# Layer 3 of a recommendation kernel: Gram columns as weights in four column groups, W2 moving, in two chunks

### What does this kernel compute?

```python
e = stack([tbl_f[ids[:, f]] for f in range(64)], axis=1)      # (512, 64, 16)
x = e
outs = []
for W, b in ((W0, b0), (W1, b1), (W2, b2)):                   # 128 channels each
    z = einsum('bhd,bfd->bhfd', x, e).reshape(B, h * 64, 16)
    x = einsum('oc,bcd->bod', W, z) + b[None, :, None]
    outs.append(x.sum(axis=2))
h = concatenate(outs + [dense_ctx], axis=1)                   # 3 * 128 + 16
h = maximum(h @ W_top1 + b_top1, 0)                           # 512
h = maximum(h @ W_top2 + b_top2, 0)                           # 256
y = h @ W_top3
```

### What was edited?

`layer3_chunk(c)` takes 32 batch rows. For each field the 128x32 slice of `gram` now stands in the array, in the column group `f % 4`, and the 128x128 slice of W2 moves; the output of group j lies on partitions 32j to 32j+31 of the bank `acc`, so that 16 fields add up in each group. ACT (chunk 0) or DVE (chunk 1) copies the four partial sums to SBUF, and `fold_chunk(c)` adds and turns them with one matmul against a stacked identity, a new small input. Chunk 0 stands ahead of the last tile's `gram_of`; eight idle matmuls become two, and they write another bank.

```diff
+COL_GROUPS = 4
+CHUNK_B = P // COL_GROUPS
+CHUNKS = CORE_B // CHUNK_B
...
+        part_sb = sb("part_sb", [P, CHUNKS, HID])
+        fold_sb = sb("fold_sb", [P, CHUNK_B])
...
+        part_ps = [acc[:, c * HID:(c + 1) * HID] for c in range(CHUNKS)]
+        idle_ps = y[(TILES * QUADS + TOP1 // P) % Y_BANKS][:, 0:P]
+        sum3_ps = acc[:, CHUNKS * HID:CHUNKS * HID + CORE_B]
...
+            dve.wait_ge(part_done[1], 1)
+            dve.tensor_copy(part_sb[:, 1, :], part_ps[1]).then_inc(part_taken[1], 1)
...
             take_gram(TILES - 2)
+            act.wait_ge(part_done[0], 1)
+            act.activation(part_sb[:, 0, :], part_ps[0], ACT.Copy).then_inc(part_taken[0], 1)
             take_gram(TILES - 1, (0,))
 
             act.wait_ge(layer3_done, 1)
             act.wait_ge(bias_sums_ready, 1)
-            act.activation(sum3[:, :], acc[:, 0:CORE_B], ACT.Identity, bias=bias_sums[:, 2:3]).then_inc(sum3_ready, 1)
-
-            act.wait_ge(top_in, 7 * 16)
+            act.activation(sum3[:, :], sum3_ps, ACT.Identity, bias=bias_sums[:, 2:3]).then_inc(sum3_ready, 1)
+
+            act.wait_ge(top_in, 8 * 16)
...
             def keep_busy(count):
 
                 for n in range(count):
-                    pe.matmul(acc[:, 0:P], sel_sb[:, 0, 0:P], sel_sb[:, 0, 0:P], start=True, stop=True)
+                    pe.matmul(idle_ps, sel_sb[:, 0, 0:P], sel_sb[:, 0, 0:P], start=True, stop=True)
...
+            def layer3_chunk(c):
+
+                rows = slice(c * CHUNK_B, (c + 1) * CHUNK_B)
+                for f in range(FIELDS):
+                    w2_f = w2_early[:, f, :] if f < FIELDS // 2 else w2_late[:, f - FIELDS // 2, :]
+                    j = f % COL_GROUPS
+                    mm = pe.matmul(part_ps[c][j * CHUNK_B:(j + 1) * CHUNK_B, :], gram[:, f, rows], w2_f,
+                                   start=f < COL_GROUPS, stop=f >= FIELDS - COL_GROUPS)
+                mm.then_inc(part_done[c], 1)
+
+            def fold_chunk(c):
+
+                return pe.matmul(sum3_ps[:, c * CHUNK_B:(c + 1) * CHUNK_B], part_sb[:, c, :], fold_sb[:, :],
+                                 start=True, stop=True)
 
...
             gram_of(TILES - 2)
 
-            pe.wait_ge(top_in, 7 * 16)
+            pe.wait_ge(top_in, 8 * 16)
             pe.wait_ge(sum1_ready, 1)
             pe.wait_ge(sum1_taken, len(BATCHES))
             for m in range(TOP1 // P):
@@ -730,19 +761,21 @@
                 outs = slice(m * P, (m + 1) * P)
                 pe.matmul(top1_ps[m], wt1d_sb[:, outs], dense_sb[:, :], start=True, stop=False)
                 pe.matmul(top1_ps[m], wt1_sb[:, 0, outs], sum1[:, :], start=False, stop=False)
-            keep_busy(4)
-            gram_of(TILES - 1)
-            keep_busy(4)
             pe.wait_ge(w2_early_in, 16)
             pe.wait_ge(w2_late_in, 16)
+            pe.wait_ge(gram_ready, ROW_GROUPS * TILES // CHUNKS)
+            layer3_chunk(0)
+            gram_of(TILES - 1)
+            pe.wait_ge(part_taken[0], 1)
+            fold_chunk(0)
+            keep_busy(2)
             pe.wait_ge(gram_ready, ROW_GROUPS * TILES)
-            for f in range(FIELDS):
-                w2_f = w2_early[:, f, :] if f < FIELDS // 2 else w2_late[:, f - FIELDS // 2, :]
-                mm = pe.matmul(acc[:, 0:CORE_B], w2_f, gram[:, f, :], start=f == 0, stop=f == FIELDS - 1)
-            mm.then_inc(layer3_done, 1)
+            layer3_chunk(1)
 
             for m in range(TOP1 // P):
                 pe.matmul(top1_ps[m], wt1_sb[:, 1, m * P:(m + 1) * P], gram[:, FIELDS, :], start=False, stop=False)
+            pe.wait_ge(part_taken[1], 1)
+            fold_chunk(1).then_inc(layer3_done, 1)
             pe.wait_ge(sum3_ready, 1)
             for m in range(TOP1 // P):
                 pe.matmul(top1_ps[m], wt1_sb[:, 2, m * P:(m + 1) * P], sum3[:, :],
@@ -801,6 +834,7 @@
         "bt1": a["b_top1"].reshape(TOP1 // P, P).T, "wt2": a["W_top2"].reshape(TOP1 // P, P, TOP2).transpose(1, 0, 2),
         "bt2": a["b_top2"].reshape(TOP2 // P, P).T, "wt3": a["W_top3"].reshape(TOP2 // P, P).T,
...
+        "fold": (np.arange(P)[:, None] % CHUNK_B == np.arange(CHUNK_B)[None, :]).astype(np.float32),
```

More of the change, by code:

```diff
@@ L106, in adds_before, with build @@
     return owned("A", tile, 0) + tile
-def build(nc, ids, tables, dense, w0a, w0b, w0sq, w1, w2, bias, bias1, wt1, wt1d, bt1, wt2, bt2, wt3, sel, mask, out):
+def build(nc, ids, tables, dense, w0a, w0b, w0sq, w1, w2, bias, bias1, wt1, wt1d, bt1, wt2, bt2, wt3, sel, mask, fold, out):
     x0_scratch = nc.dram_tensor("x0_scratch", (SEL_W, ROWS), F32, kind="Internal").ap()
@@ L210, in build @@
         bias_sums_ready, layer3_done, sum3_ready = sem("bias_sums_ready"), sem("layer3_done"), sem("sum3_ready")
+        part_done, part_taken = [sem(f"part_done_{c}") for c in range(CHUNKS)], [sem(f"part_taken_{c}") for c in range(CHUNKS)]
         top1_done, top2_done, top3_done = sem("top1_done"), sem("top2_done"), sem("top3_done")
@@ L273, in _ @@
             sp.dma_start(w2_early[:], w2[:, 0:FIELDS // 2, :]).then_inc(w2_early_in, 16)
-            for t, s in ((dense_sb, dense), (bt1_sb, bt1), (bt2_sb, bt2), (wt3_sb, wt3)):
+            for t, s in ((dense_sb, dense), (bt1_sb, bt1), (bt2_sb, bt2), (wt3_sb, wt3), (fold_sb, fold)):
                 sp.dma_start(t[:], s).then_inc(top_in, 16)
```

### What did one profiled run look like?

How to read it: one execution, slowest core, us unless ns; L and a number is a source line. 1 busy time by engine, 2 the same in 40 slices (tenths; PEclk the granted TensorE clock), 3 DMA queues, 4 the chain that set the end, 5 groups by cost and what they waited for, 6 DMA issues and landing times.

```text
span 195.4 us, 2732 instructions; the slowest of 8 cores (184.5 to 195.4 us)
## 1 busy us (share of the span) xinstructions
PE 173.8 (89%) x840; PEld 140.1 (72%) x840; DVE 122.3 (63%) x350; ACT 84.7 (43%) x264; POOL 129.9 (66%) x113
## 2 busy tenths in 40 slices
PE   0959599786809999999999999999999999999995
PEld 0539497564607887788788687788678788789995
DVE  1150548799609586888985887898578698910001
ACT  2001428693402043685834477652568786210002
POOL 2777077779999564899999999589279889500000
PEclk9995569999995899999999999999999999969999
DMA  5968957725996047600314400000196000000000
GB/s 57 242 206 171 292 138 116 287 48 84 102 225 242 5 109 74 78 2 5 3 16 148 95 0 2 0 3 2 44 384 277 3 0 0 0 3 3 0 0 0
DMA packets 10592, 16.94 MB, mean 87 GB/s; under 512 B 2434, under 2 KB 8514, under 8 KB 10322
## 3 DMA queue, kind: packets, MB, share of 16 engines
q1 hardware_dynamic: 9554, 16.52, 33.1%
q0 software_dynamic: 1024, 0.26, 2.5%
HBM read 16.09 MB, written 0.69 MB: 86 GB/s over the span
## 4 chain that ended last, share of the span: by engine, by line
PE 71%; DMA 16%; POOL 5%; ACT 2%; another core or an unknown queue 2%; issue 1%; SPq 1%; DVE 1%
PE y L671 14%; PE y L675 13%; PE y L672 13%; PE acc L640 11%; DMA pair<-x_scratch 7%; PE acc L741 7%; DMA emb<-in_tables,rows 6%; POOL emb L293 3%; PE gram_ps L688 3%; PE y L607 2%; POOL w_lo L301 2%; PE acc L659 2%; ACT w_hi L508 1%; DMA x_scratch<-emb 1%
## 5 line engine op out<-in xcount | busy, mean ns | idle before, releaser
L447 DVE SCALAR_TENSOR_TENSOR acc_v<-y,x0t,acc_v 128x128 f32<-128x128 f32 x264 | 72.7, 341 | 14.8 <-PE y L675 14.7
L548 ACT ACTIVATE prod<-y,x0t 128x128 f32<-128x128 f32 x216 | 61.5, 370 | 43.8 <-PE y L675 39.5
L340 POOL TENSOR_TENSOR acc_p<-acc_p,prod 128x512 f32<-128x512 f32 x38 | 50.4, 1327 | 15.1 <-ACT prod L548 11.5
L671 PE MATMUL y<-w_hi,x_hi 128*128 128x512 f32 x128 | 54.4, 425 | 2.2 <-DVE w_lo L395 1.8
L675 PE MATMUL y<-w_hi,x_lo 128*128 128x512 f32 x128 | 50.8, 397 | 0.0
L672 PE MATMUL y<-w_lo,x_hi 128*128 128x512 f32 x128 | 50.7, 396 | 0.0
L293 POOL DMA_INDIRECT emb<-in_tables,rows x32 | 34.9, 1089 | 10.3 <-issue 4.7
L640 PE MATMUL acc<-z,w_sb 128*128 128x256 f32 (+1 forms) x160 | 34.9, 372 | 3.5 <-DVE z L414 3.5
L640 PEld LDWEIGHTS acc<-z,w_sb 128*128 128x128 f32 x160 | 29.3, 218 | 7.8 <-issue 3.2
L671 PEld LDWEIGHTS y<-w_hi,x_hi 128*128 128x128 f32 x128 | 24.3, 190 | 10.8 <-issue 5.4
L675 PEld LDWEIGHTS y<-w_hi,x_lo 128*128 128x128 f32 x128 | 24.2, 189 | 5.7
(11 more groups left out here) (71 smaller groups left out, 135.1 us busy)
## 6 DMA issues: line engine op xcount, KB each, us to landing
w_whole<-in_w SPq DMA_DIRECT2D x8, 512.0 KB, 5.2
w_early<-in_w SPq DMA_DIRECT2D x1, 2048.0 KB, 19.0
z<-in_w SPq DMA_DIRECT2D x1, 2048.0 KB, 7.9
xs<-x_scratch SPq DMA_DIRECT2D x3, 512.0 KB, 7.1
pair<-x_scratch SPq DMA_DIRECT2D x6, 256.0 KB, 9.1
w_sb<-in_w0a SPq DMA_DIRECT2D x2, 512.0 KB
gram<-in_w0b SPq DMA_DIRECT2D x2, 512.0 KB
xs<-in_wt SPq DMA_DIRECT2D x1, 768.0 KB, 9.1
```

Source lines behind the costliest of these rows:

```text
L340: pool.tensor_tensor(acc_p[:], sum_of, prod[:, (first + a) % PRODS], ALU.add).then_inc(added, 1)
L447: op = dve.scalar_tensor_tensor(acc_v[:, par, k, :], y_f, x0t[:, T, f:f + 1], bias1_rows[:, :] if first else acc_v[:, par, k, :], ALU.mult ...
L548: op = act.activation(prod[:, mine % PRODS, k, :], y[n % Y_BANKS][:, k * HID:(k + 1) * HID], ACT.Copy, scale=x0t[:, T, f:f + 1])
L671: pe.matmul(bank[:, :], x1_hi[:, cols], w1_hi[:, w], start=True, stop=False)
```

### How long did it take before?

| | us |
|---|---|
| Median of 3 runs | 198.21 |
| Span of the profiled execution (slowest core, core 5) | 195.4 |
| Spans of the eight cores in it | 184.5 to 195.4 |
| PE busy / weight loads busy | 173.8 / 140.1 |
| DVE, ACT, POOL busy | 122.3, 84.7, 129.9 |
| Layer 3's share of the chain of waits (L741) | 7% |
| Last x2t of the last tile written by DVE (L488), start and length | 170.45, 0.29 |
| ScalarE's bias step of layer 3 (L591), length | 0.31 |
| Gram matmuls of tile 6 (L688, x4) in the chain of waits, at 167.32 | 0.64 |
| Copy of the last Gram matrices (L556, L492), length | 0.61, 0.60 |

### What was expected?

TensorE's own order was taken to set the end: 9.0 + 3.0 + 0.3 + 1.6 = 13.9 us against 19.4, a gain of 5.5, taken as 4.9. Forecast 193.3 us, range 189.3 to 199.0.

### Did it help?

The kernel now needs 3.0% less time.

The changed kernel took 191.43 us, the median of 4 runs (190.18 to 191.91), against 198.48 for the kernel before in the same comparison (197.02 to 199.3): a ratio of 0.970 with a 95% interval of 0.963 to 0.978. It is faster.

What follows compares the result with a forecast made beforehand.

Steps and rivals of the forecast that it cites:

- The price of a pass alone: In layer 3, one pass with 128 moving columns should take 0.108 us by itself, 27.6 us for all 256 in sequence.
- the overlap off the row groups: In layer 3, four column groups run at once as row groups do: 0.035 us a pass, 9.0 us in all.
- the stretch around layer 3: From first idle matmul to last products of the tower's first layer: 13.9 us in place of 19.4.
- The first chunk's loss to the lower clock: At layer 3's first chunk, the clock falls to 0.5 just as it would run, costing about 1.6 us more.
- the 3.0 and 0.3 assumed: Around layer 3: 3.0 us for Gram, copy, pooled products, fold and bias step; 0.3 for changes of the array's layout.
- The last allowance: On the whole gain: 5.5 us lowered to 4.9, as layer 3's first chunk may go less evenly.
- The rival of no overlap between groups: In layer 3, 27.6 us in place of 9.0, kernel about 211 us; slower by over 1% had chance 0.22 overall.
- The rival in between: In layer 3, a matmul's two passes hold up the next group: 0.054 us a pass, kernel near 198; no separate chance.

### Why the prediction came out right, and which terms were off

- **The main cause is that four column groups of the array work at once.** Layer 3 took 14.24 us before, in 128 passes of 0.111 us. It now has twice as many passes, but in four groups a pass costs 0.028 us, and the two chunks take 2 x 3.63 = 7.26 us at full clock. With all passes put into one group, and weights, moving data and chunks left as they are, a chunk took 14.09 us and the kernel 211.7. The price of a pass was 0.110 us in one group, 7.14 / 128 = 0.056 in two and 0.028 in four. Each group also has partitions of its own in the output bank, so the runs do not separate the array's share in this from the bank's.
- **The price of a pass alone, estimated at 0.108 us from passes over 256 columns, was right** (0.110 in one column group). With 128 moving columns it is not set by the weight load: 32 columns of weights or 64 make no difference. The same 0.11 us was paid before with 128 columns of weights and only 64 moving. The Trainium skill, "TensorE: Matmul & The Clock Gate", section "LDWEIGHTS (loading the stationary operand)", gives the number of weight columns divided by 1.2, in ns, which would be 107 ns for 128 columns; the 111 ns before fit a layer bound by its weight loads. That goes for full clock: at a granted clock of 0.50 the same pass took 27.54 / 128 = 0.215 us. The trace before also has narrow weights with 64 moving columns, in the last matmul of the tower:

```profile
193.29 0.27 PE L759 MATMUL acc<-h,wt_sb 128*1 128x64 f32 x2 [0.17 <-DVE h L501]
```

  These are two passes with one column of weights. Each record lasts 218 ns, and both together 0.27 us, so the second starts 0.05 us behind the first, half of the 0.11. A fixed price of 0.11 us for every pass in one group is thus unlikely, though two passes are no stream. By this reading, exchanging the operands turned a layer bound by its weight loads into one bound by moving columns, at the same 14.1 us, and so opened it to column groups.
- **Reading the overlap off the row groups was right, its efficiency was mis-sized.** Two Gram passes, which use the two halves of the array's rows, started together in the trace before and lasted 483 ns each, and the column groups also work at once. The lengths prove nothing by themselves, as a pass of layer 3 shows 273 ns at any price. The prediction took 0.035 us a pass to leave room for weight loads, 9.0 us in all; measured were 0.028 and 7.26. This is 1.7 us of the 1.8 by which the stretch around layer 3 was put too long. The Trainium skill, "TensorE: Matmul & The Clock Gate", section "Part 3: Packing small matmuls — row/col tiling", reports 2.38 times for three column tiles with 512 moving columns; here it is 14.09 / 3.63 = 3.9 times for four.
- **The stretch around layer 3 was well priced.** The prediction had 13.9 us where the kernel before took 19.37, from its first idle matmul to the last products of the tower's first layer, and measured were 12.07 on the slowest core. The first chunk's loss to the lower clock was put at 1.6 us and is 5.30 - 3.63 = 1.67. Gram, two folds, idle matmuls, pooled products and bias step take 0.64 + 0.34 + 0.53 + 1.03 + 0.21 + 0.32 and 0.06 of waits, 3.1 us together, against the 3.0 and 0.3 assumed. The copy of the last Gram, 0.75 of that 3.0, is not in the chain: a fold and the two idle matmuls, 0.87 us, run beside it.
- **The last allowance was wrong.** The sum was a gain of 5.5 us, and it was lowered to 4.9 since the first chunk might go less evenly. It did not: apart from the clock it costs what the second does, 3.63 us each on the two cores without a dip. The stretch gained 7.3 us on the slowest core and 7.6 on average. The medians differ by 7.05 us, and the ratio of 0.970 stands for 5.9, with an interval of 4.4 to 7.4. What the rest of the kernel takes from the gain is not shown; the start of the stretch scatters by several us from core to core.
- **The rival of no overlap between groups** was put at 211 us. It is what the kernel does with all passes in one group, 211.7, and nearly what it does with four groups filled one after another: 12.87 us a chunk. The rival in between, where the second pass of a matmul holds up the next group (0.054 us a pass), did not occur.
- **A step that the prediction did not have at all:** it priced the low clock at the first chunk and took for granted that the clock would come back, though the change drops six of the eight idle matmuls. In the kernel before they are needed for that: without them the clock fell to 0.5 (1.2 GHz) on every core and stayed there to the end of layer 3 and beyond, layer 3 took 27.5 us in place of 14.24 and the kernel 210.8 in place of 197 to 199. In the changed kernel a layer 3 that starts at 0.5 is back at 1.0 after some 3 us. So it was with all its passes in one group, where the clock was 0.52 at 173 to 175 us and 1.00 from 175 on. That the forecast held in spite of this is luck: had the new layer 3 kept the low clock, its 7.26 us would have been 14.5 by an estimate from the doubled price, and the gain nearly gone.
- **How the gain divides.** With the new layer 3 and everything else at its old place (both chunks behind the last Gram, eight idle matmuls), the stretch took 13.35 us on average over the cores; before it was 19.26, and as changed it is 11.64. So 5.9 us come from the price of the passes, and 1.7 us from putting the first chunk where idle matmuls ran and dropping six of these. That second part is rough, as six cores of that run showed a clock of 0.81 late in it. The other two took 13.22 us, and six cores of the changed kernel 12.03 to 12.07, which makes it 1.2; with two groups of 64 columns at the old place the mean stretch was 12.88 us, and that makes it 1.2 too.

### What carries over to other kernels?

If a float32 layer has many weights and few moving columns, and its pass price is that of its weight load, exchange the operands, so that the narrow one stands, and give neighbouring matmuls different column groups: the price falls with the number of groups, but only if neighbours in program order alternate. Two groups of 64 columns priced layer 3 as four of 32 did (7.14 and 7.26 us), without a split in chunks. Before dropping matmuls whose result nobody reads, look at the granted clock behind them, and at what stands there in their place: the new layer 3 brought the clock back by itself, and ahead of the old one the removal cost some 14 us.

### What was unexpected of the hardware?

- A steady stream of passes with 128x128 weights and 64 moving columns, with TensorE shown busy throughout, stayed at a granted clock of 0.50 for 27.5 us, while on a core that began them at 1.00, with the idle matmuls ahead, the same passes kept 1.00 for all of their 14.24 us. Passes with 32 columns of weights and 128 moving columns brought it from 0.52 to 1.00 within about 3 us, in one group as in four.
- Groups filled one after another overlapped only around a change of group: 0.41 us saved at each of three seams, the price of not quite four passes.
- The length shown for one matmul was 273 ns at 0.028, 0.056 and 0.110 us a pass alike. Starts must be counted to see the price.
